# Spreading the late Toeplitz groups of the next chunk over the convolution stage, and moving three gate parts behind later groups

### What is the reference?

```python
# x: (b, c, f, t);  u = x.transpose(0, 3, 1, 2).reshape(b * t, c, f)
# s4d: for each frequency h a causal convolution along the 64 channels
K = 2.0 * jnp.einsum('hn,hnl->hl', Cbar, vand).real
y = causal_conv(u, K) + u * Dskip[:, None]        # by FFT in the reference
y = jax.nn.gelu(y, approximate=False)
y = jnp.einsum('ch,bhl->bcl', Wout, y) + bout[None, :, None]
y = y[:, :H] * jax.nn.sigmoid(y[:, H:])
# the rest of the layer
x = y.reshape(b, t, c, f).transpose(0, 2, 3, 1) + x
g = jax.nn.sigmoid(_conv2d(_layernorm(x, w0, b0), Wg, bg, 0))
x = _conv2d(x, Wi, bi, 0)                          # 1x1 over channels
y = _conv2d(_layernorm(x * g, w1, b1), Wc, bc, 1)  # 3 taps along f
```

### What does the change do?

Before, the loop issued the Toeplitz group g + 2 of the next chunk at each iteration g from 12 to 18. Now a table says at which iteration which group is issued: 3, 5, 8, 10, 13, 15 and 18. ScalarE's gelu of each follows one step later, as before. The load of input groups 18 and 19 stands at step 7 of the stage and not at step 9. The three gate parts stand behind groups 13, 15 and 17, on ScalarE and on GpSimd, and not behind 6, 9 and 12.

```diff
-GATE_AT = (6, 9, 12)
+GATE_AT = (13, 15, 17)
...
-X_BEHIND, X_AT = 2, {9: 2, 11: 3}
+X_BEHIND, X_AT = 2, {7: 2, 11: 3}
+LATE_AT = {3: 14, 5: 15, 8: 16, 10: 17, 13: 18, 15: 19, 18: 20}
...
                 for g in range(NG):
-                    if early and early <= g + LEAD - 1 < NG:
-                        gelu(j + 1, g + LEAD - 1)
+                    if early and g - 1 in LATE_AT:
+                        gelu(j + 1, LATE_AT[g - 1])
                     high(g)
...
-                    if early and g + LEAD - 1 == NG - 1:
+                    if early and LATE_AT.get(g - 1) == NG - 1:
                         act.activation(table_load[:, :], half[:, :], ACT.Sigmoid)
...
                         early_units(early - EARLY_LAST, early)
-                    if early <= g + LEAD < NG and early:
-                        s4d(j + 1, g + LEAD)
+                    if early and g in LATE_AT:
+                        s4d(j + 1, LATE_AT[g])
                     if g >= 2:
                         conv(g - 2)
```

### What did one profiled run look like?

The page is one execution under the profiler, slowest core; times in us unless marked ns, Lnnn a source line. Parts: engine busy times, 40 slices in busy tenths (PEclk is TensorE's granted clock), DMA queues, the critical chain, the costliest instruction groups (busy, mean ns, idle before and its releaser), DMA issues.

```text
span 673.9 us, 13881 instructions; the slowest of 8 cores (668.2 to 673.9 us)
## 1 busy us (share of the span) xinstructions
PE 620.3 (92%) x4848; PEld 591.7 (88%) x4848; DVE 463.6 (69%) x1014; ACT 449.2 (67%) x977; POOL 403.8 (60%) x465
## 2 busy tenths in 40 slices
PE   2829898999999999999999999999999999899898
PEld 2328898899989999899989999899989999899887
DVE  8830475768775577778775577678775677688775
ACT  8405776678866666678876666588866766388453
POOL 1230499646466599556376599466375699366354
PEclk9957999999999999999999999999999999999999
DMA  7937700110167500100267500100267200000023
GB/s 197 244 85 139 173 1 2 29 46 1 24 193 237 186 33 1 50 26 1 57 192 231 191 2 1 50 25 2 82 179 231 92 1 1 1 2 1 1 110 138
DMA packets 40252, 54.93 MB, mean 82 GB/s; under 512 B 17766, under 2 KB 29760, under 8 KB 39728
## 3 DMA queue, kind: packets, MB, share of 16 engines
q1 hardware_dynamic: 40064, 51.16, 26.7%
q10 hardware_dynamic: 120, 2.89, 1.8%
HBM read 37.11 MB, written 16.93 MB: 80 GB/s over the span
## 4 chain that ended last, share of the span: by engine, by line
PE 72%; DVE 10%; ACT 5%; POOL 5%; DMA 4%; issue 3%; SPq 1%; DVEq 0%; POOLq 0%; ACTq 0%
PE ps L963 10%; PE ps L792 7%; PE ps L878 6%; PE ps L879 6%; PE ps L880 6%; PE ps L834 5%; PE ps L839 5%; PE ps L835 5%; PE ps L836 5%; PE ps L856 4%; DMA kdram<-z 3%; PE ps L820 3%; PE ps L936 3%; PE ps L811 3%; PE ps L895 3%
## 5 line engine op out<-in xcount | busy, mean ns | idle before, releaser
L494 POOL TENSOR_TENSOR gates<-G,gates 64x256 fp32r<-64x256 f32 x168 | 119.8, 713 | 79.8 <-ACT gates L608 73.0
L515 POOL TENSOR_TENSOR x<-x,turn 100x322 f32<-100x322 f32 x124 | 154.0, 1263 | 19.6 <-DVE turn L1267 19.1
L542 POOL TENSOR_TENSOR parts<-turn,parts 128x400 fp32r<-128x400 f32 (+1 forms) x84 | 85.6, 1026 | 62.2 <-ACT parts L697 61.6
L1267 DVE TENSOR_TENSOR turn<-ps,turn 100x322 f32<-100x322 f32 x128 | 63.1, 494 | 62.0 <-ACT turn L617 60.6
L617 ACT ACTIVATE turn<-ps 100x322 f32<-100x322 f32 x128 | 56.2, 440 | 66.9 <-PE ps L839 66.3
L878 PE MATMUL ps<-gates,parts 128*100 128x256 f32 x324 | 95.3, 294 | 1.8 <-DVE x L1330 1.2
L879 PE MATMUL ps<-gates,parts 128*100 128x256 f32 x324 | 90.9, 280 | 0.0
L880 PE MATMUL ps<-gates,parts 128*100 128x256 f32 x324 | 90.8, 280 | 0.0
L792 PE MATMUL ps<-toep,xring 128*100 128x128 f32 x542 | 70.5, 285 | 18.6 <-DMA toep<-kdram 17.2
L834 PE MATMUL ps<-Wh,parts 128*100 128x322 f32 x256 | 83.7, 327 | 1.3 <-DVE turn L1267 0.8
L792 PEld LDWEIGHTS ps<-toep,xring 128*100 128x100 f32 x542 | 65.0, 176 | 20.5 <-issue 17.7
(11 more groups left out here) (157 smaller groups left out, 1589.6 us busy)
## 6 DMA issues: line engine op xcount, KB each, us to landing
out_dram<-turn SPq DMA_DIRECT2D x80, 200.0 KB, 2.7
xring<-in_xc_dram SPq DMA_DIRECT2D x30, 400.0 KB, 4.0
x<-in_xt_dram SPq DMA_DIRECT2D x60, 192.0 KB
x<-in_xt_dram ACTq DMA_DIRECT2D x1, 2712.0 KB
toep<-kdram SPq DMA_DIRECT2D x8, 224.0 KB, 6.3
xring<-in_xc_dram SPq DMA_DIRECT2D x7, 200.0 KB, 4.8
G<-in_xc_dram SPq DMA_DIRECT2D x1, 1400.0 KB, 29.0
turn<-in_xc_dram SPq DMA_DIRECT2D x1, 1250.0 KB, 31.4
```

What stands on the lines that cost most here:

```text
L494: pool.tensor_tensor(gates[r, GL + at:GL + at + n, r], G[r, GP * g:GP * g + n, :], gates[r, GH + at:GH + at + n, r].bitcast(F32), ALU.subt ...
L515: pool.tensor_tensor(dst, dst, glu[s % 2][0:TK].rearrange("p c f -> p f c"), ALU.add).then_inc(residual_added, 1)
```

### What were the times without the change?

| | |
|---|---|
| measured time, median of 3 | 676.44 us (675.17 to 677.36) |
| profiled execution, its own time | 675.73 us |
| its span on the slowest core | 673.9 us (cores 668.2 to 673.9 us) |
| TensorE matmuls busy | 620.3 us, 92% |
| VectorE busy | 463.6 us, 69% |
| ScalarE busy | 449.2 us, 67% |
| GpSimd busy | 403.8 us, 60% |
| chain that ended last | TensorE 72%, VectorE 10%, ScalarE 5%, GpSimd 5%, DMA 4% |
| convolution matmuls (L963), share of the chain | 10% |
| Toeplitz matmuls (L792), share of the chain | 7% |
| gate parts on GpSimd (L494) | 168 of 713 ns |
| low halves on GpSimd (L542) | 84 of 1026 ns |
| high halves on ScalarE (L697) | 84 of 525 ns |

### Faster or slower?

New time over old: 0.993, so faster.

| | before | after |
|---|---|---|
| measured time, median of 6 | 676.32 us (675.17 to 677.36) | 671.36 us (670.60 to 672.30) |
| ratio | | 0.993, 95% interval 0.9917 to 0.9943 |
| span of the slowest core in the profiled execution | 673.9 us | 669.7 us |
| TensorE matmuls busy | 620.3 us | 617.0 us |
| chain that ended last | TensorE 72%, DMA 4% | TensorE 76%, DMA 5% |

What follows compares the result with a forecast made beforehand. The prediction took TensorE as the bound once the late Toeplitz groups run; closing gaps of 1.66 us per chunk less 0.6 us of new waits, over three chunks, took 3.2 us off 676.4 us: 673.2 us, range 670.0 to 677.0 us.

Steps and rivals of the forecast that it cites:

- TensorE is the bound once Toeplitz groups run, and waits before they do: Convolution phase, first three chunks: TensorE busy 5.00 of 5.00 us at 206 to 211 us, 2.97 of 4.00 before.
- The size of the gaps, 1.66 us per chunk: First half of the convolution phase: TensorE idles 36.00 - 34.34 = 1.66 us per chunk, and the change closes this.
- The longest gap comes behind a gate part on GpSimd: TensorE's longest gap, 1.03 us, comes two groups after GpSimd spent 1.55 us on a gate part.
- New waits of 0.6 us per chunk in the second half, 0.2 us for each gate part: Around groups 13, 15 and 17, crowded ScalarE and GpSimd steps give back 0.2 us per gate part, 0.6 per chunk.
- The reason given: Around groups 13, 15 and 17, half of the steps have no Toeplitz group to hide GpSimd's extra 1.55 us.
- The sum: Over the first three chunks, 3 x (1.66 - 0.6) = 3.2 us off 676.4 us, so 673.2 us.
- Stores as the way to a slower kernel: Convolution phase held by gate parts (1 us each) and stores, no DMA saving: 680.4 us; slower by over 0.3%: chance 0.14.

Runs made afterwards that it cites:

- the thin loads: Each load of the next chunk's tokens in the convolution stage brings 2 of its 100 rows; changed kernel 670.03 us, kernel before 675.55 us.

### Why was the prediction right, and which terms were off?

The main cause of the measured outcome: the change closes waits of TensorE in the first half of the convolution stage, 2.69 us per chunk; 2.13 us of them, in three steps, ended with a read-out on VectorE. It closes them mostly by giving TensorE work of its own there (Toeplitz groups). It moves no work off any engine. A convolution stage without waits for stores went from 42.0 to 40.0 us, in each of three chunks, and 0.34 us per chunk of that went back to longer waits for stores. That makes 3 x 1.64 = 4.9 us, and 4.96 us were measured (676.32 to 671.36 us).

- **TensorE is the bound once Toeplitz groups run, and waits before they do.** Right. Where these groups, late matmuls for the next chunk, stood densely TensorE took 2.31 us per iteration, the sum of its own work. In the first half it took up to 2.67 us where its own work is 1.46 us. Moving the Toeplitz groups alone gave 672.41 us, most of the gain; what the gate parts add to it is within the noise.
- **The size of the gaps, 1.66 us per chunk.** This was the term mis-sized. It was the stage's length less TensorE's busy time, and drawn matmuls run over into the gaps behind them. From start to start the waits were 2.69 us, of which the changed kernel keeps 0.25 us.
- **The longest gap comes behind a gate part on GpSimd.** Right, with the step between them left open. The gate part held up a subtraction on GpSimd, and a normalization on VectorE that began with it took 1.35 us in place of 0.54. Moving the gate parts alone gave 673.82 us, and that wait fell from 1.21 to 0.46 us. By the chain the rest comes from VectorE's own order: a normalization of 0.54 us stands ahead of the read-out for which TensorE waits, and it does so too in the last chunk, which has no gate parts in this loop.
- **New waits of 0.6 us per chunk in the second half, 0.2 us for each gate part.** Too high: 0.46 us, and only 0.24 of it is a gate part's, the one behind group 17. The other 0.22 us, between convolutions 14 and 15, stands as well in the kernel whose gate parts were left in place. The gate parts behind 13 and 15, where a Toeplitz group stands at the same iteration, leave no wait of their own. The reason given, that steps without a Toeplitz group have nothing to hide it, fits: with the gate parts moved alone, and a Toeplitz group at every iteration from 12 to 18, both waits are absent.
- **The sum.** Per chunk 1.66 - 0.6 = 1.06 us was forecast, and 1.98 us was the gain of a stage without store waits. The sum had no term for longer store waits, which took back 0.34 us per chunk. The two errors partly cancel: 3 x 0.92 = 2.8 us too little against 3 x 0.34 = 1.0 us too much. That 673.2 us missed by only 1.8 us is in part luck.
- **Stores as the way to a slower kernel.** The forecast said that one store already held VectorE for 3.90 us at the end of the second chunk. That was the store's length in the chain; VectorE worked meanwhile, and its own wait was 1.26 us (core 4, VectorE's timeline before):

```profile
375.64 0.57 DVE L1234 TENSOR_TENSOR turn<-ps,obias 128x400 f32<-128x400 f32 x1 [1.26 <-DMA out_dram<-turn]
```

  The mechanism exists but is small. With the token loads cut to 2 of 100 rows the changed kernel took 670.03 us, 1.33 us less, and the kernel before 675.55 us, with an interval of its ratio (0.9981 to 1.0004) that includes no change. The shorter stage moves the same bytes and its store waits are longer; without them the gain is 5.5 us.

The two parts of the change overlap. A stage without store waits gained 1.8 us by the Toeplitz groups alone, 1.1 us by the gate parts alone, and 2.0 us by both, since both act on the same long wait: one removes what makes it, the other puts TensorE's own work ahead of it. The earlier load of input groups 18 and 19 belongs to the Toeplitz part, since these groups are used earlier; it was not tried by itself, so its share is not shown.

### What carries over to other kernels?

This is what one kernel shows. Work of the bounding engine that can stand anywhere in a loop belongs where that engine waits for a chain of others, spread out, and not in a row at the end; in a row it only makes a stretch that is bound already longer. Side work of the other engines does less harm behind such filler, where its delay is covered: alone it was worth 1.1 us per stage, beside the spread filler only 0.15 us. A loop that got shorter should be read again for waits that it did not have, here those for stores. To size such gaps, take start-to-start times of one repeated group and compare the slow ones with the fastest, because the busy time of pipelined matmuls hides short waits.

### What did the runs show of the hardware?

- A normalization in place on VectorE (100x512 f32) took 0.54 us alone and 1.31 to 1.35 us when it began together with a subtraction on GpSimd. Begun behind a running GpSimd instruction it ended 0.28 to 0.29 us after that one. A wait for the other engine shows as a longer instruction here, not as idle time.
- At the start of the last chunk's convolution stage the granted clock of TensorE fell to its lower level, 1.2 GHz, on some cores. The kernel before, core 7, by stretch:

```profile
637.00:638.50 1.50, 1.29 (x9) 1.29 (x10) 1.19 (x2) 1.23 (x2) 1.18 (x3) 0.99 0.00 0
638.50:641.50 3.00, 3.00 (x15) 2.87 (x13) 1.06 (x2) 1.24 (x2) 2.09 (x2) 0.50 0.18 67
641.50:645.00 3.50, 3.44 (x22) 3.20 (x22) 2.57 (x5) 1.60 (x3) 1.48 (x2) 0.94 0.16 60
```

  For 3 us it was 0.50, after TensorE had waited 0.28, 0.41 and 1.05 us for the other engines; core 5 has the same three waits and kept its clock. From the second convolution to the third it then took 2.72 us, and 1.46 us on core 5. The last stage lasted 36.2 to 36.5 us with the full clock and 37.6 to 37.9 us without it: on 7 of 8 cores before, on 3 of 8 after, on 3 of 8 in the kernel before with the thin loads, and on 5 of 8 in each of the other three kernels. What decides it stays open; it is no part of the gain that is counted above, which comes from the first three chunks.
